# Value blocks of a local attention: eight wide transfers a tile in place of sixteen, with new orders of work on four engines

## The edit

A block of 32 tokens' values now goes out in one transfer that writes both places, so that there are 8 a tile. To make this one access pattern, odd blocks keep their two halves of keys in swapped order, and the scores' keys and the mask are swapped to match; all transfers of a tile now wait for the product two tiles back. The zeros at the start cover four blocks in place of one. All four lists of steps are written anew. Weights, arithmetic and engines of the steps stay.

```diff
@@ -1544,7 +1544,7 @@
         self.part = sbl("lay_turned", [P, 2 * INNER7])
         self.qk = sbl("lay_qk", [P, 2 * INNER7])
         self.v = sbl("lay_v", [P, 2, INNER7])
-        self.blocks = sbl("lay_v_blocks", [P, WT, BLOCKS7, H7 // 2, DK7])
+        self.blocks = sbl("lay_v_blocks", [P, WT * BLOCKS7, H7 // 2, DK7])
         self.oT = sbl("lay_oT", [P, 2, PAIRS7, P])
         self.qT = sbl("lay_qT", [P, PAIRS7, 2, P])
         self.kT = sbl("lay_kT", [P, PAIRS7, WIN + LW])
@@ -1574,19 +1574,19 @@
 
 ORDER = {
     "tensor": (
-        "T0:-1 gate:-2 V0:-1 v1:0 T1:-1 v0:0 value:-2 V1:-1 mlp:-2 x:1 out:-1 rk0:1 shift:-1 kT0:0 qT0:0 rk1:1 S0:0 mlpT:-1 "
-        "kT1:0 rq1:1 qT1:0 rq0:1 S1:0"
+        "x:1 out:-1 kT0:0 kT1:0 shift:-1 rk0:1 qT0:0 rk1:1 S0:0 mlpT:-1 qT1:0 rq0:1 gate:-1 S1:0 rq1:1 value:-1 v1:1 v0:1 T0:0 "
+        "V0:0 T1:0 mlp:-1 V1:0"
     ),
     "scalar": (
-        "O0:-1 C1:-1 O1:-1 v1:0 v0:0 x:1 bring:0 rk0:1 kT0:0 qT0:0 rk1:1 square_k:1 kT1:0 E0:0 qT1:0 rq1:1 mlpT:-1 rq0:1 square_q:1 "
-        "C0:0 E1:0 gate:-1"
+        "x:1 kT1:0 kT0:0 qT0:0 rk0:1 rk1:1 square_k:1 mlpT:-1 qT1:0 E0:0 rq0:1 gate:-1 rq1:1 E1:0 square_q:1 C0:0 O0:0 C1:0 "
+        "v1:1 O1:0 bring:2 v0:1"
     ),
     "vector": (
-        "M1:-1 squares_q:0 D1:-1 N1:-1 straight_q:0 add_q:0 value:-2 straight_k:0 mlp:-2 add_k:0 scale_k:0 out:-1 scale_q:0 "
-        "shift:-1 moments:-1 normalize:-1 M0:0 squares_k:1 D0:0 N0:0"
+        "squares_k:1 D0:0 M1:0 N0:0 value:-1 D1:0 straight_k:1 N1:0 squares_q:1 add_k:1 mlp:-1 straight_q:1 scale_k:1 add_q:1 "
+        "out:0 scale_q:1 shift:0 moments:0 normalize:0 M0:1"
     ),
     "gpsimd": (
-        "clamp_q:0 root_q:0 bias:-1 table:2 eps:-1 rstd:-1 turned_k:1 clamp_k:1 turned_q:1 root_k:1"
+        "table:1 bias:-1 turned_k:1 clamp_k:1 turned_q:1 root_k:1 clamp_q:1 root_q:1 eps:0 rstd:0"
     ),
 }
 
@@ -1623,7 +1623,6 @@
     at = lambda n: n % WT
     W = lambda n, name: lb.w(layer_of(n), name)
     pair = banks[:, SLOTS:SLOTS + 2, 0:UNIT * SPAN // 2]
-    laid_by = (16, 16, 14)
 
     with stage(nc, "lay", names) as (block, s):
 
@@ -1657,7 +1656,7 @@
 
         def wait_laid(e, n):
 
-            count = (layer_of(n) + 1) * laid_by[at(n)]
+            count = (layer_of(n) + 1) * 2 * BLOCKS7
             if is_news(e, f"laid{at(n)}", count):
                 e.wait_ge(s[f"laid{at(n)}"], 16 * count)
 
@@ -1681,21 +1680,17 @@
                     e.wait_ge(s["values_psum"], NU * (n - WT) + NU)
                 elif n == 0:
                     e.wait_ge(s["first_zeroed"], 1)
+                if n >= 2 and a < WT - 1:
+                    e.wait_ge(s["values_psum"], NU * (n - 2) + NU)
                 for r in range(2):
                     wait_read(e, ("v", r, n))
-                    v = lb.v[:, n % 2, 512 * r:512 * (r + 1)]
-                    own, before = slice(DK7 * r + WIN, DK7 * r + SPAN), slice(DK7 * r, DK7 * r + WIN)
                     for b in range(BLOCKS7):
-                        src = v[WIN * b:WIN * (b + 1)]
-                        e.dma_start(lb.blocks[own, a, b].rearrange("p h d -> p (h d)"), src).then_inc(s[f"laid{a}"], 16)
-                        if b < BLOCKS7 - 1:
-                            e.dma_start(lb.blocks[before, a, b + 1].rearrange("p h d -> p (h d)"), src).then_inc(s[f"laid{a}"], 16)
-                if a < WT - 1:
-                    if n >= 2:
-                        e.wait_ge(s["values_psum"], NU * (n - 2) + NU)
-                    for r in range(2):
-                        e.dma_start(lb.blocks[DK7 * r:DK7 * r + WIN, a + 1, 0].rearrange("p h d -> p (h d)"),
-                                    lb.v[P - WIN:, n % 2, 512 * r:512 * (r + 1)]).then_inc(s[f"laid{a}"], 16)
+                        o = DK7 * r + WIN * ((b + 1) % 2)
+                        k = BLOCKS7 * a + b
+                        readers = slice(k, min(k + 2, WT * BLOCKS7))
+                        src = lb.v[WIN * b:WIN * (b + 1), n % 2, 512 * r:512 * (r + 1)]
+                        e.dma_start(lb.blocks[o:o + WIN, readers].rearrange("p b h d -> p b (h d)"),
+                                    src.unsqueeze(1).to_broadcast([WIN, readers.stop - readers.start, 512])).then_inc(s[f"laid{a}"], 16)
 
             for t in range(WT):
                 e.wait_ge(s["whole_normed"], t + 1)
@@ -1787,9 +1782,9 @@
                     for b in range(BLOCKS7):
                         for odd in range(2):
                             r = slice(DK7 * odd, DK7 * (odd + 1))
-                            keys = at(n) * P + WIN * b
-                            mm = e.matmul(pair[WIN * b:WIN * (b + 1), odd, j * SPAN:(j + 1) * SPAN],
-                                          lb.qT[r, 4 * i + j, n % 2, WIN * b:WIN * (b + 1)], lb.kT[r, 4 * i + j, keys:keys + SPAN],
+                            keys = lb.kT[r, 4 * i + j, at(n) * P + WIN * b:at(n) * P + WIN * b + SPAN].rearrange("p (t k) -> p t k", t=2)
+                            mm = e.matmul(pair[WIN * b:WIN * (b + 1), odd, j * SPAN:(j + 1) * SPAN].rearrange("p (t k) -> p t k", t=2),
+                                          lb.qT[r, 4 * i + j, n % 2, WIN * b:WIN * (b + 1)], keys[:, ::-1] if b % 2 else keys,
                                           start=False, stop=True, skip_group_check=True)
                 mm.then_inc(s["scores_psum"], 1)
 
@@ -1808,7 +1803,7 @@
                                 h = UNIT * i + 4 * jj + 2 * r + odd
                                 rows = slice(DK7 * r, DK7 * (r + 1))
                                 mm = e.matmul(pair[DK7 * odd:DK7 * (odd + 1), r, jj * P + WIN * b:jj * P + WIN * (b + 1)],
-                                              lb.blocks[rows, at(n), b, block_place(h)[1]],
+                                              lb.blocks[rows, BLOCKS7 * at(n) + b, block_place(h)[1]],
                                               lb.probT[rows, u % 2, 2 * odd + jj, WIN * b:WIN * (b + 1)],
                                               start=True, stop=True, skip_group_check=True)
                 mm.then_inc(s["values_psum"], 1)
@@ -2091,7 +2086,7 @@
                 e.wait_ge(s["xg_ready"], n + 1)
                 e.tensor_tensor(lb.xgb[:, n % 2], lb.xg[:, n % 2], W(n, "b2"), ALU.add).then_inc(s["xgb_ready"], 1)
 
-            e.memset(lb.blocks[:, 0, 0], 0.0).then_inc(s["first_zeroed"], 1)
+            e.memset(lb.blocks[:, 0], 0.0).then_inc(s["first_zeroed"], 1)
             for what, i, n in work_of("gpsimd"):
                 if what in ("table", "eps", "rstd", "bias"):
                     {"table": table, "eps": eps, "rstd": rstd, "bias": bias}[what](n)
@@ -2308,7 +2303,8 @@
     back = (np.arange(P) % WIN)[:, None] + WIN - np.arange(SPAN)[None]
     band = np.where((back >= 0) & (back <= WIN), 0.0, MASKED)
     nothing_before = (np.arange(P)[:, None] < WIN) & (np.arange(SPAN)[None] < WIN)
-    addl("band_masks", np.concatenate([np.where(nothing_before, MASKED, band), band], 1))
+    swapped = ((np.arange(P) // WIN % 2)[:, None] * WIN + np.arange(SPAN)[None]) % SPAN
+    addl("band_masks", np.concatenate([np.take_along_axis(m, swapped, 1) for m in (np.where(nothing_before, MASKED, band), band)], 1))
     addl("next_token", np.eye(P, k=1))
     last_to_first = np.zeros((P, P))
     last_to_first[P - 1, 0] = 1
```

## The computation

```python
def local_attention(q, k, v):                     # w = WINDOW = 32
    ...
    def look(t):
        p = jnp.pad(t, ((0, 0), (0, 0), (1, 0), (0, 0), (0, 0)))
        return jnp.concatenate([p[:, :, :nw], p[:, :, 1:]], axis=3)
    bk2, bv2 = (look(bk), look(bv))
    ...
    sim = jnp.einsum('bhwie,bhwje->bhwij', bq, bk2) * QK_SCALE
    sim = jnp.where(mask, -jnp.finfo(sim.dtype).max, sim)
    attn = jax.nn.softmax(sim, -1)
    out = jnp.einsum('bhwij,bhwje->bhwie', attn, bv2)
...
for i in range(DEPTH):                            # DEPTH = 6, HEADS = 16, DIM_HEAD = 64
    x = attn_layer(shift_tokens(x), Wqkv[i], q_scale[i], k_scale[i], Wo[i]) + x
    x = ffn_layer(shift_tokens(x), ln_g[i], ln_b[i], W1[i], b1[i], W2[i], b2[i]) + x
```

## Where the time went without the edit

| what | us |
|---|---|
| time, median of 3 runs | 715.96 (715.51 to 717.27) |
| the profiled execution | 716.33, span 714.3 |
| products with the values (L1810), first to last start | 340.9 to 695.8 |
| busy in 470 to 492 of the trace: PE, DVE, ACT, POOL | 19.60, 19.97, 17.59, 16.74 |
| ACT, mean of one: copy of 512 columns (L1846), square (L1864), exponentials (L1881), copy of mlpT (L1858) | 0.60, 1.06, 0.63, 0.46 |
| DVE, mean of one: straight (L1924), add (L1934), scale (L1940), squares (L1928) | 1.22, 1.22, 1.34, 1.21 |
| DVE, mean of one: M (L2002, L2006), D (L2012, L2014), N (L2020) | 0.69 + 0.69, 0.68 + 0.20, 0.69 |
| DVE, mean of one: value (L1972, three of), mlp (L1977), out (L1962) | 0.35, 0.29, 0.29 |
| a transfer of values: hold of SP's queue, issue to landing | 0.58, 2.0 (up to 4.6) |
| PE waiting for such a transfer before L1810 | 11.3 in 9 waits |

### One profiled run, no edit

The page is one execution under the profiler, slowest core; times in us unless marked ns, Lnnn a source line. Parts: engine busy times, 40 slices in busy tenths (PEclk is TensorE's granted clock), DMA queues, the critical chain, the costliest instruction groups (busy, mean ns, idle before and its releaser), DMA issues.

```text
span 714.3 us, 18445 instructions; the slowest of 8 cores (699.1 to 714.3 us)
## 1 busy us (share of the span) xinstructions
PE 600.2 (84%) x7436; PEld 395.4 (55%) x7436; DVE 499.4 (70%) x1015; ACT 416.8 (58%) x817; POOL 331.2 (46%) x264
## 2 busy tenths in 40 slices
PE   5279798879999989965888988999898999898874
PEld 1144454535666666623566665666565666666663
DVE  5965444386774524545889887788887788899853
ACT  3322123259789922233677877677686777778740
POOL 1243211241220011055877777478578477776702
PEclk9599989999999999986999998999998999999976
DMA  8005000072211000052262163225125321211210
GB/s 266 38 2 217 1 0 1 0 203 75 60 27 35 2 1 0 1 167 54 51 198 52 51 180 86 61 58 193 43 51 171 102 61 51 50 46 47 54 47 11
DMA packets 18756, 50.23 MB, mean 70 GB/s; under 512 B 5680, under 2 KB 6704, under 8 KB 17520
## 3 DMA queue, kind: packets, MB, share of 16 engines
q1 hardware_dynamic: 17952, 34.62, 17.8%
q10 hardware_dynamic: 720, 14.44, 5.9%
HBM read 27.22 MB, written 0.20 MB: 38 GB/s over the span
## 4 chain that ended last, share of the span: by engine, by line
DVE 18%; PE 16%; SPq 10%; DMA 4%; issue 3%; ACT 3%; POOL 2%; DVEq 0%; POOLq 0%; ACTq 0%
PE banks L1738 6%; SPq L1690 5%; SPq L1692 5%; DMA lay_v_blocks<-lay_v 4%; DVE lay_qk L1940 4%; PE banks L1810 3%; DVE lay_squares L1928 3%; PE banks L1768 2%; DVE lay_qk L1924 2%; DVE lay_max L2002 2%; DVE lay_scores L2006 2%; DVE lay_qk L1934 2%; PE banks L1749 2%; PE banks L1791 1%; DVE lay_sum L2012 1%
## 5 line engine op out<-in xcount | busy, mean ns | idle before, releaser
L1738 PE MATMUL banks<-lay_weights,lay_xT 128*128 128x512 f32 x216 | 120.2, 644 | 2.1 <-ACT lay_xT L1838 2.1
L2071 POOL TENSOR_TENSOR lay_rnorm<-lay_norm,constants_sb 128x16 f32<-128x16 f32 x36 | 121.1, 3364 | 1.5
L2054 POOL TENSOR_TENSOR lay_turned<-lay_raw,lay_table 128x1024 f32<-128x1024 f32 x36 | 85.2, 2367 | 37.4 <-ACT lay_raw L1846 32.6
L100 POOL TENSOR_SCALAR norm_veps<-norm_moments 128x2 f32<-128x2 f32 x20 | 4.4, 222 | 144.2 <-DVE norm_moments L537 120.1
L1744 PE MATMUL banks<-constants_sb,lay_qk 128*128 128x128 f32 x288 | 46.9, 289 | 16.4 <-DVE lay_qk L1940 16.4
L1846 ACT ACTIVATE lay_raw<-banks 128x512 f32<-128x512 f32 x72 | 43.0, 598 | 23.2 <-PE banks L1738 19.7
L1940 DVE TENSOR_TENSOR lay_qk<-lay_qk,lay_rnorm 128x1024 f32<-128x1024 f32 x36 | 48.5, 1348 | 7.1 <-DVE lay_x_mlp L1962 3.6
L1810 PE MATMUL banks<-lay_probT,lay_v_blocks 64*64 64x32 f32 x2304 | 42.4, 224 | 12.9 <-DMA lay_v_blocks<-lay_v 11.3
L1744 PEld LDWEIGHTS banks<-constants_sb,lay_qk 128*128 128x128 f32 x288 | 35.4, 151 | 30.7 <-issue 20.6
L1810 PEld LDWEIGHTS banks<-lay_probT,lay_v_blocks 64*64 64x64 f32 x2304 | 38.9, 139 | 18.7 <-issue 11.9
L1177 DVE TENSOR_REDUCE att_max<-banks 128x1 f32<-128x384 f32 (+3 forms) x48 | 28.9, 602 | 28.8 <-PE banks L1050 27.4
(11 more groups left out here) (331 smaller groups left out, 1417.3 us busy)
## 6 DMA issues: line engine op xcount, KB each, us to landing
lay_v_blocks<-lay_v SPq DMA_DIRECT2D x276, 64.0 KB, 2.0
lay_weights<-layers ACTq DMA_DIRECT2D x5, 2820.0 KB, 11.8
weights_later_sb<-weights_later SPq DMA_DIRECT2D x1, 3787.5 KB, 13.0
lay_weights<-layers SPq DMA_DIRECT2D x1, 2820.0 KB, 13.5
weights_sb<-weights SPq DMA_DIRECT2D x1, 2636.5 KB, 14.5
att_queries<-att_rotated SPq DMA_DIRECT2D x28, 64.0 KB, 2.0
att_keys<-att_rotated SPq DMA_DIRECT2D x26, 64.0 KB, 2.0
early_sb<-early SPq DMA_DIRECT2D x1, 1592.0 KB, 18.8
```

The costliest lines, as they stand in the source:

```text
L1738: mm = e.matmul(out[:], lb.xT[:, at(n) * P:(at(n) + 1) * P], W(n, "qkv")[:, 512 * c:512 * (c + 1)], start=True, stop=True)
L2054: e.tensor_tensor(halves(lb.part[:, part_of[what]]), halves(lb.raw[:, part_of[what]])[:, :, ::-1], sin.unsqueeze(1).to_broadcast([P, H7, 2 ...
L2071: e.tensor_tensor(lb.rn[:, k, h], lb.norm2[:, k, h], half.to_broadcast([P, H7]), ALU.pow).then_inc(s[f"rnorm_ready_{what}"], 1)
```

## Expected

The prediction took a loop bound by ACT and DVE in turns, 21.5 us a tile against 20.5: 17 times 1.0 is 17 us more, discounted to some 12, giving 728 us, range 702 to 740.

## On the chip

The kernel now needs 0.78% more time.

The changed kernel takes 721.38 us (718.62 to 724.72, 6 runs) against 715.9 us (715.07 to 717.27, 6 runs) of the kernel before: a ratio of 1.0078, 95% interval 1.0042 to 1.0113. It is slower by about 5.5 us.

A forecast was written before the change was run, and what follows sets the result against it.

The forecast's parts named there:

- What the transfers give back: Eight transfers fewer and v copied nearly a round ahead take transfers off the path: 0.8 us a tile, some 13 us.
- the late rounds: Where the sixteen transfers on SP's queue run late, PE waits; the next two rounds take 42.5 us, 3.1 more than undisturbed.
- one wait of 1.02 us: In an undisturbed tile of 19.7 us, DVE's one idle, before the normalization; nearly all the rest is DVE work.
- ACT's list: GELU and two table loads of 1.28 us enter ACT's path to the second exponentials: about 10.5 us from scale_q to D1.
- the length of the loop: ACT's 10.5 us to D1 plus DVE's 11.0 us to the next scale_q: 21.5 us a tile against 20.5.
- A third was taken off the total: Discount on the loop's 17 us loss, to some 12, as steps may overlap somewhat better than added.
- The strongest way to the other side: Second exponentials come in time, the round stays 19.7 us, only the transfers' gain remains: 703 us; faster by over 0.3% had 0.31.

## Afterwards

### Why the prediction was wrong

The forecast was 728 us, 12 more than before, in a range of 702 to 740: the direction was right, the size more than twice the 5.5 us measured.

*What the transfers give back.* The prediction took an average of 20.5 us a tile before, 19.7 us undisturbed, and 13 us to be had. On the slowest core that nearly held: with the wide transfers put under the old orders of work, rounds of 19.66 us run through and 15 of them take at most 297.5 us on any core, where the slowest core of the kernel before needed 308.7 us. The mean core gains 5.9 us, and the whole kernel took 706.1 to 710.0 us, a ratio of 0.988. The prediction saw the late rounds as a matter of SP's queue. The traces show more: the ten rounds above 22 us on the cores of the kernel before all lie beside a load of 2.8 MB of weights. It also called an undisturbed round nearly all DVE work with one wait of 1.02 us; DVE waits 0.45 us for PE and 0.21 us ahead of the scale of q besides.

*What makes the new order slow.* The prediction named ACT's list: GELU, its table load and Exp's table load had come to lie ahead of the second exponentials, so that DVE would wait before D1 (the sum of the second half of the heads). That is the main cause of the longer round, and with it of the measured outcome. In the trace of the changed kernel ACT runs from 502.90 to 507.51 through load 1.28, GELU 0.88, a copy, load 1.28 and the exponentials 0.63, though the scores for the exponentials are ready at 505.21, and DVE waits 0.95 us in every round, 16.3 us in all, where the kernel before waited 1.0 us once. With GELU replaced by a function that needs no table the round fell from 20.42 to 19.98 us, 0.44 of the 0.74 us lost per round, and the 15 rounds from 306.7 to 299.8 us on the mean core. The kernel before has the same two loads a tile. An attempt to keep them and move GELU behind the second exponentials cut the wait before D1 to 0.19 us but made the kernel 5.6% longer than the kernel before, so that no order that keeps both loads and wins the time back is shown. The Trainium skill, "ScalarE: Activation LUTs", section "What ACT_TABLE_LOAD costs", states about 1283 ns for the load and about 1380 ns of drain; the trace agrees with the load (1.28 us) and shows no such drain here: the copy ends at 505.57, the load starts at 505.58 and the exponentials 0.02 us behind it.

*The step that failed: the length of the loop.* The prediction added busy times of single steps and came to 21.5 us a round, 1.0 above the average before; measured is 20.42, no more than that average. From the end of scale_q to D1 it had 10.5 us, the trace has 10.08 (497.46 to 507.54); from D1 to the end of the next scale_q it had 11.0 us, the trace has 10.34 (487.12 to 497.46), although that stretch holds a wait of 0.40 us that nobody foresaw. The cause is mostly that a step's time in the rows overlaps the next one's: a square, an add or a straight with 1.21 us follows its neighbour after 1.13 us (489.67, 490.80, 491.93). The twelve DVE steps from D1 to the end of the scale of q sum to 10.6 us by their durations and fill 9.9 us from start to start, the wait left out; the other 0.3 us are the scales, taken at 1.34 us each and measured at 1.23, and rounding. The chain of waits of the kernel before had that figure, 1.12 us for a sum of squares, beside the 1.21 of the table. A third was taken off the total for it, from 17 us to 12, which was not enough. By the prediction's own sum, 15 rounds of 20.42 us in place of 20.5 are 1 us less, so that the direction, slower, did not come from the term that was to give it. On the mean core, whose average round before was only 20.1 us, the rounds do lose 4.9 us; the average of 20.5 fits the slowest cores alone.

*What was not foreseen: GpSimd's roots.* The lists move GpSimd's second clamp beside an add of DVE; its second root lay beside DVE's adds and straights before too. The clamp takes 1.15 us in place of 0.26, the second root 3.92 in place of 3.73, and the scale of q waits 0.40 us for it. With the roots alone left out an undisturbed round is 20.21 us, 0.21 less, but others are longer by up to 2.2 us, and the 15 rounds together are no shorter (306.7 to 307.9 us, against 306.2 to 307.3). With tables and roots left out the round is 19.78 us, so that about 0.1 us of the 0.74 has no cause shown. One part that no run took apart: the two steps of the normalization take 0.74 and 0.49 us in place of 0.28 and 0.28, as they now run beside GpSimd's product of the table (499.18 to 499.91) and its bias (499.87 to 500.32).

*Why a loss of 0.74 us in each round is so small in the end.* 15 rounds lose 11.1 us, and of the lateness of the slowest core's rounds 13.5 us are gone and 1.0 is new, together 1.4 us less; a later first output (2.6 us) and a longer end (1.3 us), neither shown to come from the change, make the sum of the two profiled executions, 2.5 us more. The rest up to 5.5 us lies in runs of which there is no trace. The mean core, which had fewer late rounds to lose, got 7.5 us longer. The strongest way to the other side, with 703 us, was a round of 19.7 us without late ones: the wide transfers have this round under the old orders, with 706.1 to 710.0 us, and the new ones miss it.

### What to carry to other kernels

When the order of steps is laid out anew, walk each engine's list between two points where another engine waits for it, and count the table loads that fall there: behind work that nobody waits for the two loads cost DVE next to nothing here (one wait of 1.0 us in the whole stage), ahead of work that is waited for they cost 0.44 us a round. Sum a loop by starts, not by durations, and take the undisturbed round and the late rounds apart, since a change may mend one and harm the other. A small transfer on a critical path should be issued before a large one, whoever issues that: here, with the sixteen old transfers under the new orders, two of them issued 0.3 and 0.9 us behind a load of weights kept PE waiting 5.9 us longer than its other input did.

### What the runs showed of the hardware

- DVE and GpSimd hold each other up, and it counts which of the two has begun. GpSimd's clamp of 128x16 takes 0.26 us alone and 1.15 us when it starts beside an add of DVE (490.97, next to the add of 490.80), and ends 0.1 us behind it; a product of the same 128x16 took 0.22 us alone and 1.22 beside a straight. A straight of DVE takes 1.19 us alone and 1.78 or 2.26 us where GpSimd's turned product still runs, and sums of squares, with one input, take 1.21 us on average in both kernels. The Trainium skill, "GPSIMD Engine Reference", section "Key points", names "contention with DVE instructions in a 2-port perf mode or with two SBUF inputs"; the trace agrees in these pairs, all with two inputs on DVE, but not in every one: a root that had begun at 508.02 took 2.93 us, as short as it gets, beside a straight from 508.38 that took its 1.19.
- In the changed kernel and in that with GELU moved behind the exponentials a root of 128x16 takes 2.93, 3.92 or 6.19 us in nearly every round. The excess is 0.99 us where it starts behind the start of a straight, and 3.26 us with GELU moved, where it starts 0.07 us behind that of a straight with two more two-input steps at distances of 1.13 us. An estimate from these: 0.99 and twice 1.13 are 3.25, as if the root had waited for one step in the changed kernel and for three with GELU moved. Why for one there and for three here stays open.
- Of two transfers of 64 KB issued 0.3 and 0.9 us behind one of 2.8 MB by another engine, the first landed after 9.4 us and the second after 11.0, instead of 2.0 us.
- One wide transfer of 128 KB holds SP for 0.60 us and lands after 2.4 us, where one of 64 KB needs 0.58 and 2.0: twice the bytes cost 0.02 us of the queue and 0.4 us of the landing.
